# Summing the second layer's scan states by accumulating transpositions, and two expert pieces a scan step

## The diff under test

In the second layer (groups 16 to 31) each sum over states is no longer one 128x512 product with the identity but four 128x128 transpositions that accumulate in the bank, so that y arrives with positions on the partitions. D times u is made by ScalarE in place in `Y` and enters the bank as the first transposition; VectorE only copies the bank out. GpSimd's pair additions stay as they were. In the last stage silu(z) is transposed alone, and VectorE multiplies it by y in PSUM after the transposition, tile by tile. The first layer's experts get two pieces a scan step instead of seven every four steps.

```diff
--- before.py
+++ after.py
@@ -403,6 +403,8 @@
             sum_done, y_done, picked, pool_added, sq_done = (sem("s_" + a) for a in ("sum_done", "y_done", "picked", "pair_added", "square_done"))
             dt1_in, u1_in, zeroed = sem("s_dt1_in"), [sem(f"s_u1_in{b}") for b in range(B)], sem("s_zeroed")
 
+            PAIRED = True
+            ud_done = sem("s_ud_done")
             H, YS = bank[0:4], bank[4]
             hC = [wk(6), wk(7), wk(8), wk(19)]
             side.y_done = y_done
@@ -411,13 +413,17 @@
 
                 return g >= side.PAIRS
 
+            def across(g):
+
+                return g >= GROUPS // 2
+
             single = [(i,) for i in range(NS)]
             mixed = [u for q in range(0, NS, 4) for u in ((q, q + 1), (q + 2,), (q + 3,))]
-            units = [mixed if paired(g) else single for g in range(GROUPS)]
+            units = [mixed if PAIRED and paired(g) else single for g in range(GROUPS)]
             pairs = [[u for u in us if len(u) == 2] for us in units]
             sums0 = [sum(len(us) for us in units[:g]) for g in range(GROUPS + 1)]
             pairs0 = [sum(len(ps) for ps in pairs[:g]) for g in range(GROUPS + 1)]
-            y_at = [2 if paired(g) else 1 for g in range(GROUPS)]
+            y_at = [2 if pairs[g] else 1 for g in range(GROUPS)]
 
             def ring(s):
 
@@ -499,17 +505,29 @@
                     nc.tensor.matmul(YS[:, :], dtwT[:, g % NJ * P:(g % NJ + 1) * P], xds[:, g // NJ % B, :],
                                      start=True, stop=True).then_inc(dt_done, 1)
 
+                def turned(src, first, end):
+                    for c in range(NJ):
+                        ins = nc.tensor.matmul(YS[:, c * P:(c + 1) * P], src[:, c * P:(c + 1) * P], ident[:, :],
+                                               start=first and c == 0, stop=end and c == NJ - 1, is_transpose=True)
+                    return ins
+
                 def add_up(g, v):
                     u = units[g][v]
                     if v == 0:
                         at_least(pe, y_done, g)
                         pe.wait_ge(pre_read, min(g + 2, GROUPS))
+                        if across(g):
+                            pe.wait_ge(ud_done, g - GROUPS // 2 + 1)
+                            turned(Y[:, g % (B * NJ), :], True, False)
                     if len(u) == 2:
                         pe.wait_ge(pool_added, pairs0[g] + pairs[g].index(u) + 1)
                     else:
                         pe.wait_ge(hC_done, g * NS + u[0] + 1)
-                    nc.tensor.matmul(YS[:, :], ident[:, :], hC[ring(g * NS + u[0])], start=v == 0,
-                                     stop=v == len(units[g]) - 1).then_inc(sum_done, 1)
+                    if across(g):
+                        turned(hC[ring(g * NS + u[0])], False, v == len(units[g]) - 1).then_inc(sum_done, 1)
+                    else:
+                        nc.tensor.matmul(YS[:, :], ident[:, :], hC[ring(g * NS + u[0])], start=v == 0,
+                                         stop=v == len(units[g]) - 1).then_inc(sum_done, 1)
 
                 def first_step(pe):
                     free(pe, "pe")
@@ -569,6 +587,10 @@
                     at_least(act, hC_done, s - 3)
                     nc.scalar.activation(H[i % 4][:, :], delta[g % 2], ACT.Exp,
                                          scale=An[vb // B][:, g % NJ, i:i + 1]).then_inc(dA_done, 1)
+                    if i == 1 and across(g):
+                        act.wait_ge(du_done, g + 1)
+                        y = Y[:, g % (B * NJ), :]
+                        nc.scalar.activation(y, y, ACT.Copy, scale=dsk[1][:, g % NJ:g % NJ + 1]).then_inc(ud_done, 1)
                     if y_at[g] + 3 <= i <= y_at[g] + 6 and g < GROUPS - 1:
                         prep(g + 1, i - y_at[g] - 3)
                     if g == 1 and i == 0:
@@ -643,8 +665,11 @@
             def dve_y(dve, g):
                 j, k, gy = g % NJ, g // NJ // B, g % (B * NJ)
                 dve.wait_ge(sum_done, sums0[g + 1])
-                nc.vector.scalar_tensor_tensor(Y[:, gy, :], Y[:, gy, :], dsk[k][:, j:j + 1], YS[:, :],
-                                               ALU.mult, ALU.add).then_inc(y_done, 1)
+                if across(g):
+                    nc.vector.tensor_copy(Y[:, gy, :], YS[:, :]).then_inc(y_done, 1)
+                else:
+                    nc.vector.scalar_tensor_tensor(Y[:, gy, :], Y[:, gy, :], dsk[k][:, j:j + 1], YS[:, :],
+                                                   ALU.mult, ALU.add).then_inc(y_done, 1)
 
             def vector(dve):
                 def first_step(dve):
@@ -1304,7 +1329,7 @@
                      "pe": ((4, 28),), "act": ((4, 28),)}
             SCATTER, ROOM_BACK = (4, 38), (4, 63)
             FIRST = {"sp": (4, 57), "pe": (4, 61), "act": (4, 61), "dve": (4, 61)}
-            STEPS_OF_7 = 4
+            RATE = 2
 
             def __init__(self, w):
                 super().__init__(w)
@@ -1384,14 +1409,14 @@
                     self.ex.before(name, eng)
                 k = b * NJ * NS + n - (self.FIRST["pe"][0] * NJ * NS + self.FIRST["pe"][1])
                 if k >= 0:
-                    for p in range(k * 7 // self.STEPS_OF_7, (k + 1) * 7 // self.STEPS_OF_7):
+                    for p in range(k * self.RATE, (k + 1) * self.RATE):
                         if p < (self.ex.N + 2) * self.ex.PIECES:
                             self.ex.one(name, eng, *divmod(p, self.ex.PIECES))
 
             def after(self, name, eng):
                 if name == "pool":
                     return
-                done = (2 * B * NJ * NS - self.FIRST["pe"][0] * NJ * NS - self.FIRST["pe"][1]) * 7 // self.STEPS_OF_7
+                done = (2 * B * NJ * NS - self.FIRST["pe"][0] * NJ * NS - self.FIRST["pe"][1]) * self.RATE
                 for p in range(done, (self.ex.N + 2) * self.ex.PIECES):
                     self.ex.one(name, eng, *divmod(p, self.ex.PIECES))
                 if name == "sp":
@@ -1622,11 +1647,11 @@
                             if p == 11 + r // 2:
                                 dve.wait_ge(C["tanh_done"], t + 1)
                                 V.scalar_tensor_tensor(v[r], zth[r], 1.0, v[r], ALU.add, ALU.mult).then_inc(C["silu_done"], 1)
-                            if p == 12 + r // 2:
-                                dve.wait_ge(C["silu_done"], t + 1)
-                                V.tensor_tensor(v[r], v[r], Y[:, t, :], ALU.mult).then_inc(C["v_done"], 1)
                             if p == 15 + 2 * r:
                                 dve.wait_ge(C["vt_done"], t + 1)
+                                gated = VT[r % 2][:, :].rearrange("p (j s) -> p j s", j=NJ)
+                                V.tensor_tensor(gated, gated, Y[:, t0:t0 + NJ, r * P:(r + 1) * P], ALU.mult).then_inc(C["v_done"], 1)
+                                dve.wait_ge(C["v_done"], t + 1)
                                 V.tensor_tensor(X_t, X_t, VT[r % 2][:, :], ALU.add).then_inc(C["x2_done"], 1)
                             if p == 16 + 2 * r:
                                 dve.wait_ge(C["x2_done"], t + 1)
@@ -1720,7 +1745,7 @@
                         for r in range(NJ):
                             t = t0 + r
                             if p == 14 + 2 * r:
-                                pe.wait_ge(C["v_done"], t0 + NJ)
+                                pe.wait_ge(C["silu_done"], t0 + NJ)
                                 at_least(pe, C["x2_done"], t - 1)
                                 for j in range(NJ):
                                     last = nc.tensor.transpose(VT[r % 2][:, j * P:(j + 1) * P], v[j][:, r * P:(r + 1) * P], ident[:, :])
```

## What the kernel has to compute

```python
def mixer(ctx, z, ...):                   # z = layernorm(x)
    u     = silu(conv(in_proj_w @ ctx))   # 4 batches x 512 channels x 512 positions
    delta = softplus(dt_proj_w @ dt_lo + dt_proj_b)
    # 16 states a channel:
    state = state * exp(delta * A) + (delta * u) * B_t
    y_t   = einsum('ben,bn->be', state, C_t)       # the sum over the 16 states
    y     = (y + D * u) * silu(z)
    return swapaxes(y, 1, 2)                       # back to positions x channels

x = x + mixer0(ctx, layernorm(x))
x = x + ffn0(layernorm(x))      # 8 experts, top 1 (512 wide), and a shared expert (512)
x = x + mixer1(ctx, layernorm(x))
x = x + ffn1(layernorm(x))      # 8 experts, top 2 (352 wide), and a shared expert (1408)
```

## Baseline

| | |
|---|---|
| Median of 3 runs | 2212.36 us |
| Profiled execution | 2214.67 us, span 2212.9 us |
| TensorE matmul, weight load | 1919.9 us (87%), 886.2 us (40%) |
| VectorE | 1376.4 us (62%) |
| ScalarE | 851.7 us (38%) |
| GpSimd | 1053.0 us (48%) |
| 1000 to 1100 us | TensorE 96.05, VectorE 89.38, ScalarE 60.86, GpSimd 82.78 us, granted clock 1.00 |
| 1200 to 1300 us | TensorE 97.41, VectorE 89.38, ScalarE 62.00, GpSimd 81.32 us, granted clock 1.00 |
| 1300 to 1400 us | TensorE 62.87, VectorE 68.64, ScalarE 22.49, GpSimd 49.03 us, granted clock 0.74 |

### Profiler output for the unedited kernel

One profiled execution on the slowest core, in us unless ns is written; L12 is line 12 of the kernel. 1 busy time (PEld: TensorE's weight loads), 2 busy tenths in 40 slices (PEclk: granted clock), 3 DMA queues, 4 the chain that ended last, 5 costly groups with the idle time before them and its releaser, 6 DMA issues. The chain is left out here.

```text
span 2212.9 us, 18696 instructions
## 1 busy us (share of the span) xinstructions
PE 1919.9 (87%) x5135; PEld 886.2 (40%) x5135; DVE 1376.4 (62%) x1893; ACT 851.7 (38%) x1372; POOL 1053.0 (48%) x927
## 2 busy tenths in 40 slices
PE   8846678779688777799999994999999999999997
PEld 2212133334233243344444442545455555555553
DVE  6799999889889876798989896563211111111100
ACT  5746554546465445456565651110011111111111
POOL 0057776676667647677888883110741110111111
PEclk9968899999899789899999996999999999999998
DMA  5098300301302105666868646112656655566554
GB/s 195 30 307 199 152 10 10 152 15 49 125 39 100 72 6 180 270 219 242 317 216 333 220 173 219 57 58 86 235 155 183 181 174 175 163 187 177 182 162 150
DMA packets 102625, 341.62 MB, mean 154 GB/s; under 512 B 16944, under 2 KB 17968, under 8 KB 84480
## 3 DMA queue, kind: packets, MB, share of 16 engines
q1 hardware_dynamic: 89008, 312.09, 40.6%
q0 software_dynamic: 13520, 28.40, 5.9%
HBM read 276.53 MB, written 65.74 MB: 155 GB/s over the span
## 5 line engine op out<-in xcount | busy, mean ns | idle before, releaser
L608 POOL TENSOR_TENSOR work<-work,big 128x512 f32<-128x512 f32 x512 | 654.8, 1286 | 229.8 <-DVE bank L661 228.6
L511 PE MATMUL bank<-work,ident 128*128 128x512 f32 x928 | 517.9, 668 | 200.6 <-DVE work L641 165.7
L661 DVE TENSOR_TENSOR_SCAN bank<-bank,work 128x512 f32<-128x512 f32 x512 | 624.6, 1220 | 91.5 <-POOL work L608 50.7
L570 ACT ACTIVATE bank<-work,An 128x512 f32<-128x512 f32 x512 | 347.8, 689 | 325.0 <-DVE work L641 323.5
L511 PEld LDWEIGHTS bank<-work,ident 128*128 128x128 f32 x928 | 170.0, 205 | 490.0 <-DVE work L641 336.5
L641 DVE TENSOR_TENSOR work<-bank,big 128x512 f32<-128x512 f32 x512 | 344.0, 672 | 10.8 <-PE bank L511 10.6
L1758 PE MATMUL bank<-Y,big 128*128 128x512 f32 x528 | 257.9, 592 | 0.0
L1596 POOL DMA_INDIRECT out_rows<-Y,meta x39 | 61.3, 1572 | 373.9 <-ACT Y L1268 274.2
L1291 DVE SCALAR_TENSOR_TENSOR work<-work,bank 128x352 f32<-128x352 f32 (+1 forms) x62 | 35.9, 579 | 295.2 <-ACT work L1281 295.2
L1029 PE MATMUL bank<-W,work 128*128 128x512 f32 x384 | 194.4, 611 | 0.0
L1772 PE MATMUL bank<-big,W 128*128 128x512 f32 x352 | 168.3, 592 | 0.0
(11 more groups left out here) (250 smaller groups left out, 2317.7 us busy)
## 6 DMA issues: line engine op xcount, KB each, us to landing
big<-bc_d SPq DMA_DIRECT2D x64, 1024.0 KB, 6.7
work<-gate SPq DMA_DIRECT2D x39, 704.0 KB, 4.2
work<-up SPq DMA_DIRECT2D x39, 704.0 KB, 4.1
W<-gate SPq DMA_DIRECT2D x23, 1024.0 KB, 5.1
W<-up SPq DMA_DIRECT2D x23, 1024.0 KB, 4.8
W<-down SPq DMA_DIRECT2D x23, 1024.0 KB, 5.3
work<-down SPq DMA_DIRECT2D x39, 512.0 KB, 3.6
work<-xs_d SPq DMA_DIRECT2D x62, 256.0 KB, 4.9
```

The source lines that it names most:

```text
L511: nc.tensor.matmul(YS[:, :], ident[:, :], hC[ring(g * NS + u[0])], start=v == 0, stop=v == len(units[g]) - 1).then_inc(sum_done, 1)
L570: nc.scalar.activation(H[i % 4][:, :], delta[g % 2], ACT.Exp, scale=An[vb // B][:, g % NJ, i:i + 1]).then_inc(dA_done, 1)
L608: nc.gpsimd.tensor_tensor(dBu[i % 2], du[g % 2], Bb[:, i, :], ALU.mult).then_inc(dBu_done, 1)
L661: nc.vector.tensor_tensor_scan(H[i % 4][:, :], H[i % 4][:, :], dBu[i % 2], 0.0, ALU.mult, ALU.add).then_inc(scan_done, 1)
```

## Forecast, written ahead of the run

TensorE was taken to hold VectorE back through ScalarE in the scan beside the experts. Savings of about 14, 4, 3 to 4 and perhaps 2 us, less about 1, were summed to 22 us: 2190 us, range 2172 to 2210.

## Timing with the edit

Run time stayed within half a per cent, up by 0.22%.

The changed kernel took 2218.68 us (median of 20 runs, 2210.13 to 2224.09) against 2213.08 us of the kernel before in the same comparison; the ratio is 1.0022, 95% interval 1.0013 to 1.0030. It is slower by about 5 us, where 22 us less had been forecast.

What follows compares the result with a forecast made beforehand.

Steps and rivals of the forecast that it cites:

- The transpositions: Second layer's scan: four for 0.60 us replace 0.95 us a sum, freeing 0.26 us of TensorE a step, less 0.04.
- What lay behind that wait: Scan beside the experts: TensorE holds VectorE back through ScalarE; most of the 14.1 us of waits should go.
- Two pieces a step: Scan beside the experts: takes back some 0.2 us of TensorE a step; 2.12 us a step, about 14 us saved.
- The experts' early end: Late scan: some 23 more steps without expert gates at about 2.05 us each, 4 us saved.
- the experts' remainder and the last sum: End of the scan stage, where both now come late: 3 to 4 us saved.
- The groups before the experts: Four groups with sixteen sums each, ahead of the expert work: may give 2 us.
- The front of the last stage: Last stage: gating moved behind the transposition costs about 1 us.
- The way to the other side: Expert stretch into last stage: shorter transpositions leave TensorE gaps, granted clock falls and stays low, 2225 us; no separate chance.

## Afterwards

### Why the prediction was wrong

The main cause: two expert pieces a scan step cost 29.9 us, and the rest of the change had gained 23. With the whole change except its rate, so with the old seven pieces every four steps, the kernel took 2188.81 us, against 2211.91 us before and 2218.68 us with two a step.

- **The transpositions: right.** They were to free TensorE by replacing two matrix instructions of a sum (0.95 us by their busy time) with four transpositions (0.60 us), and to take away most of the scans' wait for ScalarE while the wait for GpSimd stays. With the old rate a sum's four took 0.54 us, the scans' wait for ScalarE fell from 14.1 to 4.0 us in 1000 to 1300 us, the wait for GpSimd went from 16.8 to 18.0, and a group of sixteen steps from 35.3 to 34.0 us. From the start of group 20 (the first with pair additions on GpSimd) to the last scan that is 13.4 us; 2.7 of these lie in group 20, which is as much shorter with the new front of the last stage alone, where the scan is that of before, so they aren't surely the transpositions'.
- **What lay behind that wait: half seen.** The prediction named TensorE, which holds ScalarE, alone. With the second layer's logarithm left out of the kernel before, so that ScalarE loads no tables there, the same wait fell to 0.5 us and a group to 33.9 us with TensorE as loaded as ever. A group's two table loads of 1.28 us and TensorE's hold together made ScalarE late; without either it is in time. By the Trainium skill, page "ScalarE: Activation LUTs", section "What ACT_TABLE_LOAD costs", a load is about 1283 ns; the rows, with a mean of 1283 ns, agree. The same section adds about 1380 ns of drain to each switch; here the logarithm starts at 1169.49 us, right behind a load of 1.28 us that began at 1168.20, so a switch costs 1.28 us in these traces.
- **Two pieces a step: the step that failed.** The prediction charged them as load: 0.2 us a step of TensorE, the gates on VectorE a seventh more densely, 2.12 us a step. From 1000 to 1300 us a step took 300 / 130 = 2.31 us, and with the old rate 34.0 / 16 = 2.13. Load wasn't the price. With two of the four gate and two of the four up products left out, TensorE was busy 72 to 80% of the time and the kernel still took 2216.87 us. The price is order and lead, the number of steps between a piece and the instruction of another engine that waits for it. ScalarE runs its list in order and has the copy of an expert's down product between two exponentials. With seven pieces every four steps the last down product is put in the eighth step of a tile and the copy three steps behind it; with two a step only two steps lie between. ScalarE then stood 53.7 us before that copy in 300 us (19.4 with the old rate), the exponentials behind it came late, and the scans waited 21.2 us for them and not 4.0. With two a step but eight steps a tile, so that the tiles met the same steps of every group, that wait was 58.8 us, every group took about 36 us instead of 34.0, also where the granted clock was 1.00 throughout, and the kernel 2206.80 us: 18.0 us for the lead. (The copy came one step earlier in the group and its product in the same step; which of the two, distance or place, costs is open.)
- **The other 11.9 us** between that kernel and the changed one. The prediction left the transfers out. At seven steps a tile the experts' weights are fetched faster and at shifting places, and meet the loads of B and C: a down product waited 3.52 us for its weights near 1210 us, and its group took 41.1 us. With those loads cut to one partition the changed kernel took 2206.36 us, 12.3 us less. That the 11.9 us are this collision is likely and not shown: 4.2 of the 12.3 us lie in the group in whose last steps the experts begin (52.6 to 48.4 us), and the old rate is no faster there (53.0). Small loads were not tried with tiles of eight steps.
- **The experts' early end: no gain.** Some 23 more steps without gates were to save 4 us at 2.05 us a step. These 23 steps took 52.2 us, 2.27 a step, where the kernel before needed 50.4 us for the same steps with gates: a loss of 1.8 us. The group before the last took 37.6 us after 35.3. TensorE's granted clock was 0.50 to 0.55 from 1300 us on, so it ran almost only at the lower level, 1.2 GHz; what that cost wasn't tried apart. The 3 to 4 us for the experts' remainder and the last sum don't show either: behind the last scan the changed kernel took 866.3 us and the one with the old rate, which still has a remainder there, 865.5.
- **The groups before the experts: about the size, cause open.** They were to give 2 us. Group 20 starts 4.5 us earlier in the changed kernel, but 2.4 us earlier also in the kernel that has nothing but the new front of the last stage.
- **The front of the last stage: wrong sign.** Its gating behind the transposition was charged with 1 us. Alone on the kernel before it took 2206.10 us against 2212.73, and the part behind the last scan was 3.0 us shorter; the rest of that gain lies in the scan, whose code was untouched, and stays unexplained. TensorE's wait before the gates' transpositions fell from 4.8 to 0.7 us in some 100 us, because it transposes silu(z) without waiting for the products with y.
- **The way to the other side.** The forecast's slower case, 2225 us by a lower granted clock, came near the time but not the cause. The clock did fall, from 1.00 to 0.97, 0.98 and 0.93 in the three windows from 1000 to 1300 us. But with small loads of B and C it was 0.97, 1.00 and 0.89 at full products and 0.90, 0.91 and 0.81 at half the gate and up products, and those two kernels took the same time (2206.36 and 2206.39 us). Into the start of the last stage it stayed low as forecast (0.51 from 1300 to 1400 us, 0.74 with the old rate), but from the last scan to the end the two kernels differ by 0.8 us.

The sum came out at 2190 us, close to the 2188.81 us of the kernel with the old rate. That is partly luck: a front that gained where it was charged with a cost, and a late phase that gained nothing.

### What to carry to other kernels

When work of another stage is put between the steps of a loop, count the steps between each piece and the instruction on every in-order engine that waits for it; here a higher rate shortened that lead from three steps to two although every engine had room, and the engine that was held delayed the loop's own work behind it. Test a rate apart from the change that is to make room for it: here one half gained 23 us and the other lost 30. Where a wait seems to come from one engine, look at what the waiting engine does itself just before (table loads here); either remedy gave about the same microseconds, and whether both together give more wasn't tried.

### What the runs showed of the hardware that was not expected

- A lighter engine wasn't a faster loop: with 72 to 80% of TensorE busy, not 84 to 94%, the kernel with two pieces a step took the same time.
- Eight matrix instructions of a down product took 5.12 us behind an idle time of 3.52 us of TensorE (granted clock 0.83 in 1210 to 1220 us), 5.30 us near 1277 us, shortly behind 2.23 us of idle time that VectorE ended (0.90 in 1270 to 1280 us), and 3.60 us in most rows of eight: in these two rows the wait was followed by a slower product, whatever had caused it.
- VectorE's predicated copy of 128x512 took 947 ns in the mean before and 1396 ns in the changed kernel in 1000 to 1300 us, 962 ns with the old rate. A row of 1.54 us begins 0.33 us behind a GpSimd product. The cause wasn't tried; the copy comes once a group, so it is about 0.4 us a group.
- By the Trainium skill, page "TensorE: Matmul & The Clock Gate", section "Part 4: PE-mode transpose", one transposition of 128x128, measured in bf16, took about 275 ns in a kernel's context. The accumulating ones here, in f32, show 275 ns each as well, but overlap: 389 of them keep the engine busy for 51.3 us, 0.13 us each.
